# More constant products on TensorE ahead of three kinds of step of a 32-sequence transformer kernel

## The chip, the cores and the metric

The kernel runs on one core of a Trainium2 chip. The metric is the device time of one execution in microseconds. PE stands for TensorE, DVE for VectorE, ACT for ScalarE, POOL for GpSimd and SP for SyncE, whose queue issues most transfers. A bank is one of the eight PSUM banks of 128 partitions by 512 fp32 numbers, into which PE writes and from which DVE and ACT read.

## The reference, cut to what matters

32 sequences of 128 tokens of width 128 pass through four layers, all in fp32. Each layer adds an attention with 16 heads of 8 to the residual, and then a mixture:

```python
x = x + _L0_xattn_ref(_layernorm(x), ctx, ctx, ...)     # causal, keys and values from the context
x = x + _L0_ffn_ref(_layernorm(x), ...)                 # 8 experts, top 2, relu
x = x + _L1_xattn_ref(_layernorm(x), ctx, ctx, ...)     # no mask
x = x + _L1_ffn_ref(_layernorm(x), ...)                 # 8 experts, top 2, gelu
x = x + _L2_xattn_ref(_layernorm(x), ctx, ...)          # causal self-attention, cross-attention, ffn
x = x + _L2_ffn_ref(_layernorm(x), ...)                 # 8 whole attentions, gated
x = x + _L3_xattn_ref(_layernorm(x), ctx, ctx, ...)     # window of 64, rotated
x = x + _L3_ffn_ref(_layernorm(x), ...)                 # 8 experts, top 2, silu
...
scores = jnp.einsum('bhqd,bhkd->bhqk', qh, kh) / jnp.sqrt(jnp.float32(DK))
attn = jax.nn.softmax(scores, axis=-1)
ctx = jnp.einsum('bhqk,bhkd->bhqd', attn, vh)
return merged @ Wo.T + bo
```

## The kernel before, in words

The sequences are cut into two streams of 16, and each stream works through its sequences in 8 pairs. Phase A is layer 0's attention over the pairs and then its mixture; phase B is the same for layer 1; phase C takes each pair through layer 2 (causal self-attention "L2a", cross-attention "L2b", a dense block, eight gated attentions) and layer 3's attention, and ends with layer 3's mixture. Between phases each stream sends its tokens to the experts through DRAM.

Every engine's program is written as one generator per stream that yields named steps. `choose_order` (L150) merges the two generators on PE by the cost and the delay that each yield states, and the other engines follow the same list (`follow`). So each engine runs a fixed order in which the two streams alternate, and an instruction that waits holds up all behind it on its engine, the other stream's too. The stated costs and delays are the same before and after the change.

An attention of one pair goes as follows. The normed tokens are turned (`turn_normed`, L367), the queries are projected, and `attend` (L414) forms the scores of both sequences, of which DVE takes row maxima (`mx`, L1594). For each sequence `scores_t` (L436) forms the transposed scores in the four "t" banks and adds the maxima (L453), ACT takes the exponential of each bank (`ex`, L1130), and `weigh` (L458, products at L463) multiplies the weights with the values into one "g" bank: 16 products in four bands, each band after its own exponential. ACT copies that bank out (`oT`), PE turns it (`turn_sums`, L472), DVE divides (`att_tok`). `weigh(0)` is the first weighing of an attention, `weigh(1)` the second. The order of a stream's steps is: scores_t(0), weigh(0), scores_t(1), turn_sums(0), weigh(1), turn_sums(1). Then `attention` (L499) turns att_tok, ACT copies the result (`attT`), and `by_token` (L384) multiplies it with the output weights: the output product, which DVE adds to the residual.

The "tail" of a pair is the gate of the mixture that follows its attention. It is computed during the next pair: `tail_turn` (L395) waits for the normed tokens `tail_tok` and turns them. In layer 1 it stands ahead of `turn_normed`, in the other layers behind it.

Banks come from rings. `open_bank` (L346) takes the next bank of a ring and waits until its last content has been read; `filled` signals the readers; `taken` waits for a reader. Everything here uses ring "g", banks 4 to 7.

`turn_normed` already multiplies constants: after it has opened its bank and before it waits for the normed tokens, it multiplies a bf16 identity with the stored masks (128 rows by 512 columns) into that bank 4, 6, 8 or 10 times. The results are never read, since the turn that follows overwrites them. These products stand at L372.

Of the kernel before, what the change touches and what calls it, by code (L numbers as in the profile page):

```python
# [14 lines left out]
P = 128  # L15
NSEQ = 32
NB = 2
# [164 lines left out]
def build(nc, A, out, totals):  # L182
    with ExitStack() as ctx:
        def sb(name, shape, dt=F32):
            return ctx.enter_context(nc.sbuf_tensor(name, shape, dt))

        def two(name, shape, dt=F32):
            return [sb(f"{name}{s}", shape, dt) for s in range(STREAMS)]
# [23 lines left out]
        ident = sb("ident", [P, P])  # L212
        identb = sb("identb", [P, 2, P], BF16)
        masks = sb("masks", [P, 4, P], BF16)
# [14 lines left out]
        h_tok, hh_tok, tail_tok = (two(n, [P, NB, P]) for n in ("h_tok", "hh_tok", "tail_tok"))  # L229
# [12 lines left out]
        att_tok, attT = two("att_tok", [P, NB, P]), two("attT", [P, NT])  # L242
# [69 lines left out]
        def W(name):  # L312
            return wproj[:, PROJ.index(name), :]
# [13 lines left out]
        def seq(b):  # L327
            return slice(b * P, (b + 1) * P)

        def chunk(c):  # L330
            return slice(c * P, (c + 1) * P)
# [5 lines left out]
        def _(pe):  # L337
# [3 lines left out]
            for p in range(HP):  # L341
                mm = nc.tensor.matmul(bank[6][0:NE, 0:P], vbias[:, p, :], W(f"Eo{p}"), start=p == 0, stop=p == HP - 1)
# [3 lines left out]
            def open_bank(ring, *key):  # L346
                i, n = banks.fill(ring, key)
                if w.new(f"taken{i}", n - 1):
                    pe.wait_ge(sem[f"taken{i}"], n - 1)
                return bank[i]  # L350

            def filled(mm, *key):
                mm.then_inc(sem[f"filled{banks.fills[key][0]}"], 1)

            def taken(*key):
                i, n = banks.fills[key]
                if w.new(f"taken{i}", n):
                    pe.wait_ge(sem[f"taken{i}"], n)

            def stream(s):  # L360
                def turn(k, src, what, width=P):
                    ps = open_bank("g", *k, what)
                    for b in range(NB):
                        mm = nc.tensor.transpose(ps[0:width, seq(b)], src[:, b, :], ident[:])
                    filled(mm, *k, what)

                def turn_normed(k, idle, src=h_tok[s]):  # L367


                    ps = open_bank("g", *k, "hT")  # L370
                    for n in range(idle):
                        nc.tensor.matmul(ps[:], identb[:, 0, :], masks[:], start=True, stop=True)  # L372
                    pe.wait_ge(sem[f"ln_ready{s}"], w.next(f"ln_ready{s}"))
                    for b in range(NB):
                        mm = nc.tensor.transpose(ps[:, seq(b)], src[:, b, :], ident[:])
                    filled(mm, *k, "hT")

                def project(k, what, *products):
                    ps = open_bank("g", *k, what)
                    for n, (weight, src) in enumerate(products):  # L380
                        mm = nc.tensor.matmul(ps[:, n * NT:(n + 1) * NT], W(weight), src[:], start=True, stop=True)  # L381
                    filled(mm, *k, what)

                def by_token(k, what, weight, src, n, rows_=P):  # L384
                    ps = open_bank("g", *k, what)
                    for b in range(NB):
                        mm = nc.tensor.matmul(ps[:, b * n:(b + 1) * n], src[0:rows_, seq(b)], weight,  # L387
                                              start=True, stop=True)
                    filled(mm, *k, what)

                def keys_values(k, key, value, rot=False):
                    project(k, "k", (key, ctxT[s]), *([(key + "s", ctxT[s])] if rot else []))
                    by_token(k, "v", W(value), ctxT[s], P)

                def tail_turn(t):  # L395
                    pe.wait_ge(sem[f"tail_ready{s}"], w.next(f"tail_ready{s}"))
                    turn(t, tail_tok[s], "tT")

                def tail_logits(t):
                    taken(*t, "tT")  # L400
# [13 lines left out]
                def attend(k, mask, rot=False, tail=None):  # L414
# [42 lines left out]

                    def weigh(b):  # L458
                        ps = open_bank("g", *k, "o", b)
                        for j in range(BANDS):  # L460
                            taken(*k, "sT", b, j)
                            for i in range(HB):
                                mm = nc.tensor.matmul(ps[32 * i:32 * i + D + 1, j * P:(j + 1) * P],  # L463
                                                      vaug[s][:, b, HB * j + i, :], ex[s][:, j, i, :],
                                                      start=True, stop=True)
                        filled(mm, *k, "o", b)
# [32 lines left out]
                def attention(k, mask, q, value_out, rot=False, tail=None, delay=0.3):  # L499
                    taken(*k, "hT")  # L500
                    project(k, "q", (q, hT[s]), *([(q + "s", hT[s])] if rot else []))
                    yield "q", 0.9 if rot else 0.45, 3.0 if rot else 2.0
                    yield from attend(k, mask, rot, tail)
                    taken(*k, "oT", NB - 1)
                    turn(k, att_tok[s], "attT")
                    yield "att", 0.25, 0.5
                    taken(*k, "attT")
                    by_token(k, "out", W(value_out), attT[s], P)
                    yield "out", 0.45, delay

                def last_tail(t):
                    tail_turn(t)
                    yield "tail turn", 0.25, 0.7
                    tail_logits(t)
                    yield "tail gate", 0.1, 3.0
                    ranks(t)
                    yield "tail ranks", 0.3, 0.0
                    yield "plan", 0.0, 14.0
# [155 lines left out]
                for i in range(PAIRS):  # L674
                    tail = (s, i - 1, "A") if i else None
                    pe.wait_ge(sem[f"c_in{s}"], 16 * (i + 1))
                    turn((s, i), c_st[s], "ctxT")
                    yield "load", 0.25, 0.8
                    k = (s, i, "L0")
                    taken(s, i, "ctxT")  # L680
                    keys_values(k, "L0k", "L0v")
                    yield "kv", 0.9, 2.0
                    turn_normed(k, 4)
                    if tail is not None:
                        tail_turn(tail)
                    yield "turns", 0.5, 0.6
                    yield from attention(k, 0, "L0q", "L0o", tail=tail)
# [5 lines left out]
                for i in range(PAIRS):  # L693
                    tail = (s, i - 1, "B") if i else None
                    k = (s, i, "L1")
                    pe.wait_ge(sem[f"ctx_in{s}"], w.next(f"ctx_in{s}", 16))
                    keys_values(k, "L1k", "L1v")
                    yield "kv", 0.9, 3.0 if i else 9.0
                    if tail is not None:
                        tail_turn(tail)  # L700
                    turn_normed(k, 4)
                    yield "turns", 0.5, 0.6
                    yield from attention(k, None, "L1q", "L1o", tail=tail)
# [5 lines left out]
                for i in range(PAIRS):  # L709
                    tail = (s, i - 1, "C") if i else None  # L710
                    k = (s, i, "L2a")
                    turn_normed(k, 4)
                    if tail is not None:
                        tail_turn(tail)
# [6 lines left out]
                    k = (s, i, "L2b")  # L721
# [10 lines left out]
                    k = (s, i, "F")  # L732
# [5 lines left out]
                    for c in range(0, CH, 2):  # L738
                        ps = open_bank("s1", *k, "h", c)
                        for j in range(2):  # L740
                            mm = nc.tensor.matmul(ps[:, j * NT:(j + 1) * NT], wf["wf1"][:, chunk(c + j)], hT[s][:],
                                                  start=True, stop=True)
# [4 lines left out]
                    for b in range(NB):  # L747
                        ps = open_bank("s2", *k, "y", b)
                        for c in range(CH):
                            mm = nc.tensor.matmul(ps[:, 0:P], hid[s][:, 0, c, seq(b)], wf["wf2"][:, chunk(c)],  # L750
                                                  start=c == 0, stop=c == CH - 1)
# [4 lines left out]
                    k = (s, i, "E")  # L756
# [5 lines left out]
                    k = (s, i, "L3")  # L762
# [9 lines left out]
                for i in range(PAIRS):  # L772
                    yield "last", 0.0, 6.0

            order.extend(choose_order([stream(s) for s in range(STREAMS)]))

        @block.sync
# [1206 lines left out]
```

## Time and profile before

| | |
|---|---|
| median of 3 runs | 3387.08 us (3380.86 to 3398.59) |
| the profiled execution's own time | 3388.41 us |
| its span in the profile | 3386.6 us |
| PE busy | 2822.5 us (83%) |
| DVE busy | 1971.3 us (58%) |
| ACT busy | 1444.0 us (43%) |
| mean granted TensorE clock | 0.925 of 2.4 GHz |
| PE products of constants, records in the trace (L372) | 648 |

Layer 0's attention fills about the first 360 us of the span, layer 1's the stretch around 500 to 890 us, with the mixtures of one stream beside the attention of the other at the joints; phase C's pairs fill 1210 to 3000 us, and the last mixture the rest. Times in the views are microseconds from the span's start. A granted clock of 1.00 is 2.4 GHz, of 0.50 is 1.2 GHz; a stretch that shows a value between mixed the two. Some matmul records are missing from the trace: of the 736 constant products that the program has, 648 are recorded.

### The profile page before, as it was taken

The numbers are of one execution on the slowest core, as the hardware profiler recorded it, in microseconds if no ns is written. First come the engines' busy times: TensorE is split into PE (matmuls) and PEld (weight loads), VectorE is DVE, ScalarE is ACT, GpSimd is POOL, SyncE is SP. The second block draws the span as 40 slices with busy tenths as digits, with TensorE's granted clock in tenths as the row PEclk, the third lists the DMA queues.
The fourth block names the chain that finished last, engine by engine and source line by source line (L and its number), as shares of the span: only waits on it lengthen the run. The fifth ranks groups of instructions, "written<-read, shape, count | busy, mean of one in ns | idle before, by whom it ended". The sixth has DMA issues, their size and how long they took to land.

```text
span 3386.6 us, 63910 instructions
## 1 busy us (share of the span) xinstructions
PE 2822.5 (83%) x24218; PEld 2069.5 (61%) x24306; DVE 1971.3 (58%) x6642; ACT 1444.0 (43%) x3218; POOL 635.2 (19%) x853
## 2 busy tenths in 40 slices
PE   5888988866797988988988988988988988987962
PEld 2444766644575965756756756756756756756852
DVE  2566445467544456666666666666667666655442
ACT  1444434343575844434434434434434434435621
POOL 0122112233312011111111111111111111111043
PEclk7888998977898999999999999999999999998987
DMA  7300646400474600000000000000000000003464
GB/s 258 116 23 23 190 144 194 149 23 25 152 216 138 208 11 8 2 9 8 3 9 7 3 9 7 3 9 7 3 9 7 3 9 4 3 4 109 136 197 126
DMA packets 146511, 217.08 MB, mean 64 GB/s; under 512 B 20376, under 2 KB 99232, under 8 KB 146080
## 3 DMA queue, kind: packets, MB, share of 16 engines
q1 hardware_dynamic: 133920, 187.80, 18.3%
q0 software_dynamic: 12288, 25.19, 2.4%
q8 instruction: 196, 3.21, 0.4%
q14 instruction: 107, 0.88, 0.1%
HBM read 159.83 MB, written 53.08 MB: 63 GB/s over the span
## 4 chain that ended last, share of the span: by engine, by line
PE 56%; DVE 19%; ACT 13%; issue 4%; DMA 4%; POOL 2%; SPq 2%; POOLq 0%; DVEq 0%; ACTq 0%
PE bank L594 6%; ACT ex L1130 5%; PE bank L443 5%; PE bank L610 5%; PE bank L381 4%; DVE mx L1594 4%; PE bank L536 4%; PE bank L387 3%; PE bank L544 3%; PE bank L463 3%; PE bank L447 3%; DMA expert<-in_moe 3%; PE bank L453 3%; PE bank L426 2%; PE bank L432 2%
## 5 line engine op out<-in xcount | busy, mean ns | idle before, releaser
L1130 ACT ACTIVATE ex<-bank 128x512 f32<-128x512 f32 x896 | 483.7, 601 | 628.7 <-PE bank L453 433.1
L1594 DVE TENSOR_REDUCE mx<-bank 128x4 bf16<-128x512 f32 x640 | 408.3, 684 | 103.7 <-PE bank L432 54.5
L943 POOL TENSOR_TENSOR rstd<-vare,power 128x2 f32<-128x2 f32 x192 | 135.7, 707 | 1409.4 <-DVE vare L1387 1409.4
L536 PE MATMUL bank<-qm,expert 128*128 128x128 f32 x1872 | 257.5, 281 | 33.1 <-DMA expert<-in_moe 30.9
L1009 POOL TENSOR_TENSOR oT<-oT 128x128 f32<-128x128 f32 x256 | 118.7, 464 | 834.9 <-DVE oT L1710 834.9
L610 PE MATMUL bank<-ev,ex 128*128 128x65 f32 x2048 | 266.1, 273 | 0.4 <-ACT ex L1130 0.4
L952 POOL DMA_INDIRECT sent<-tail_tok,pos x192 | 191.3, 997 | 381.9 <-DVE pos L1522 338.3
L610 PEld LDWEIGHTS bank<-ev,ex 128*128 128x128 f32 x2048 | 257.3, 192 | 8.4 <-DVE mx L1594 2.1
L536 PEld LDWEIGHTS bank<-qm,expert 128*128 128x128 f32 x1872 | 231.6, 194 | 50.1 <-DMA expert<-in_moe 42.1
L381 PE MATMUL bank<-hT,wproj 128*128 128x256 f32 x736 | 231.1, 410 | 16.0 <-ACT hT L1093 8.3
L426 PE MATMUL bank<-km,qb 32*128 32x512 bf16 x640 | 138.0, 439 | 127.4 <-DVE mx L1594 37.1
L443 PE MATMUL bank<-qm,kf 32*128 32x512 f32 x1280 | 210.2, 715 | 29.6 <-ACT ex L1130 12.8
L544 PE MATMUL bank<-expert,hid 128*128 128x128 f32 x1560 | 215.6, 277 | 8.3 <-ACT ex L1130 3.9
L1698 DVE TENSOR_REDUCE emax<-bank 128x4 bf16<-128x512 f32 x256 | 174.9, 686 | 63.8 <-PE bank L585 62.9
L453 PEld LDWEIGHTS bank<-identb,mx 128*128 128x128 bf16 x2560 | 156.6, 100 | 86.4 <-issue 55.3
L594 PE MATMUL bank<-qm,ek 128*128 128x256 f32 x768 | 204.5, 390 | 3.3 <-ACT ex L1130 2.7
L544 PEld LDWEIGHTS bank<-expert,hid 128*128 128x128 f32 x1560 | 193.6, 192 | 12.6 <-ACT ex L1130 6.6
L1586 DVE RECIPROCAL rden<-bank 128x16 f32<-128x16 f32 x160 | 41.0, 256 | 272.8 <-PE bank L472 271.1
L463 PE MATMUL bank<-ex,vaug 128*9 128x128 f32 x5120 | 176.9, 276 | 8.5 <-DVE mx L1594 6.4
L453 PE MATMUL bank<-identb,mx 128*128 128x128 bf16 x2560 | 175.9, 223 | 9.0 <-DVE mx L1594 9.0
L372 PE MATMUL bank<-masks,identb 128*128 128x512 bf16 x648 | 169.4, 398 | 7.6 <-issue 3.3
L426 PEld LDWEIGHTS bank<-km,qb 32*128 32x128 bf16 x640 | 33.5, 93 | 204.1 <-issue 142.8
(208 smaller groups left out, 5266.6 us busy)
## 6 DMA issues: line engine op xcount, KB each, us to landing
expert<-in_moe SPq DMA_DIRECT2D x78, 578.0 KB, 4.6
expert<-in_moe SPq DMA_DIRECT2D x78, 512.0 KB, 4.4
expert<-in_moe SPq DMA_DIRECT2D x78, 384.0 KB, 3.8
sent<-zeros SPq DMA_DIRECT2D x8, 2560.0 KB, 9.1
ex<-sent SPq DMA_DIRECT2D x234, 64.0 KB, 3.3
answered<-qm SPq DMA_DIRECT2D x234, 64.0 KB, 3.9
ctxT<-ctx_kept SPq DMA_DIRECT2D x32, 128.0 KB, 2.1
wproj<-in_wproj SPq DMA_DIRECT2D x1, 3328.0 KB
```

The source lines that it names most:

```text
L381: mm = nc.tensor.matmul(ps[:, n * NT:(n + 1) * NT], W(weight), src[:], start=True, stop=True)
L426: mm = nc.tensor.matmul(ps[i][:], qb[s][r, seq(b)], km[s][r, :, seq(b)], start=True, stop=mask is None)
L443: nc.tensor.matmul(ps[j][:], kf[s][band_rows(j), seq(b)], qm[s][band_rows(j), :, seq(b)], start=True, stop=False)
L453: mm = nc.tensor.matmul(ps[j][:, i * P:(i + 1) * P], mx[s][:, b, h:h + 1].to_broadcast([P, P]), identb[:, 1, :], start=False, stop=i == HB ...
L463: mm = nc.tensor.matmul(ps[32 * i:32 * i + D + 1, j * P:(j + 1) * P], vaug[s][:, b, HB * j + i, :], ex[s][:, j, i, :], start=True, stop=True)
L536: mm = nc.tensor.matmul(ps[:, chunk(c)], expert[s][:, t % SLOTS, chunk(c)], t_turned[s][:, t % 2, :], start=True, stop=True)
L544: mm = nc.tensor.matmul(ps[:, 0:P], t_hid[s][:, t % 2, chunk(c)], expert[s][:, t % SLOTS, 512 + c * P:512 + (c + 1) * P], start=c == 0, st ...
L594: nc.tensor.matmul(out_[:, :, i, :], ek[p % 3][s][:, i, seq(b)], eq[s][p % 3][:, :, seq(b)], start=i == 0, stop=False)
L610: mm = nc.tensor.matmul(ps[:, i * (HE + 1):(i + 1) * (HE + 1)], ex[s][:, u % 4, i, :], ev[s][:, p % 2, b, i % 2, :], start=True, stop=True)
L952: nc.gpsimd.indirect_dma_start(sent[s][:], bass.IndirectOffsetOnAxis(ap=pos[s][:, i, j:j + 1], axis=0), tail_tok[s][:, j // 2, :], None).t ...
L1130: give(nc.scalar.activation(ex[s][:, i], ps[:].rearrange("p (i q) -> p i q", i=4), ACT.Exp, scale=SCALE), *key)
L1594: give(nc.vector.tensor_reduce(mx[s][:, b, HB * i:HB * i + HB], ps[:].rearrange("p (i k) -> p i k", i=HB), AX.X, ALU.max), *k, "s", b, i)
```

## The change

It moves the constant products into a function of their own, with the identity itself, repeated four times along the columns, as the moving operand in place of the masks, and issues them at three more places, each time into the bank that the step itself overwrites next, once that bank is open and before the step's own wait:

- 4 ahead of every second weighing (80 of them, in all five attentions of a pair's way): 320 products;
- 2 ahead of every output product (48, in layers 0, 1 and 3): 96 products;
- 6 ahead of the turn of a tail in layer 1, but for the last pair's (14): 84 products.

The output product opens its bank before it waits for `attT` now, and the tail turn opens its bank before it waits for `tail_tok`; both did it the other way round. The other constants keep their number.

```diff
+                def constants(ps, idle):
+                    for n in range(idle):
+                        nc.tensor.matmul(ps[:], identb[:, 0, :], identb[:, 0, :].unsqueeze(1).to_broadcast([P, 4, P]),
+                                         start=True, stop=True)
+
                 def turn_normed(k, idle, src=h_tok[s]):
                     ps = open_bank("g", *k, "hT")
-                    for n in range(idle):
-                        nc.tensor.matmul(ps[:], identb[:, 0, :], masks[:], start=True, stop=True)
+                    constants(ps, idle)
                     pe.wait_ge(sem[f"ln_ready{s}"], w.next(f"ln_ready{s}"))
...
-                def tail_turn(t):
+                def tail_turn(t, idle=0):
+                    ps = open_bank("g", *t, "tT")
+                    constants(ps, idle)
                     pe.wait_ge(sem[f"tail_ready{s}"], w.next(f"tail_ready{s}"))
-                    turn(t, tail_tok[s], "tT")
+                    for b in range(NB):
+                        mm = nc.tensor.transpose(ps[:, seq(b)], tail_tok[s][:, b, :], ident[:])
+                    filled(mm, *t, "tT")
...
                     def weigh(b):
                         ps = open_bank("g", *k, "o", b)
+                        if b == NB - 1:
+                            constants(ps, 4)
                         for j in range(BANDS):
                             taken(*k, "sT", b, j)
...
                     yield "att", 0.25, 0.5
+                    ps = open_bank("g", *k, "out")
+                    constants(ps, 2)
                     taken(*k, "attT")
-                    by_token(k, "out", W(value_out), attT[s], P)
+                    for b in range(NB):
+                        mm = nc.tensor.matmul(ps[:, seq(b)], attT[s][:, seq(b)], W(value_out), start=True, stop=True)
+                    filled(mm, *k, "out")
...
                     if tail is not None:
-                        tail_turn(tail)
+                        tail_turn(tail, 6)
                     turn_normed(k, 4)
```

What PE's order was in layer 0, from the transposed scores of one stream's second sequence (L453) to the projection of the other stream's keys (L381); `c_st` is the context of the next pair:

```order
L453 MATMUL bank<-identb,mx 128x128 x16
L472 MATMUL bank<-ident,oT_0 128x128 x4
L387 MATMUL bank<-wproj,attT 128x128 x2
L364 MATMUL bank<-ident,c_st 128x128 x2
L463 MATMUL bank<-ex,vaug 9x128 x16
L381 MATMUL bank<-ctxT,wproj 128x256
```

The same place of PE's order now, with the lines of the changed kernel (L371 are the constants, L521 the output product, L473 the weighing):

```order
L461 MATMUL bank<-identb,mx 128x128 x16
L482 MATMUL bank<-ident,oT_0 128x128 x4
L371 MATMUL bank<-identb 128x512 x2
L521 MATMUL bank<-wproj,attT 128x128 x2
L364 MATMUL bank<-ident,c_st 128x128 x2
L371 MATMUL bank<-identb 128x512 x4
L473 MATMUL bank<-ex,vaug 9x128 x16
L385 MATMUL bank<-ctxT,wproj 128x256
```

Two and four constants have come in, one output product and one second weighing apart; nothing else has moved there.

In layer 1, PE's order was this from one stream's keys and values (L381, L387) over the tail turns and normed turns of both streams to the first scores (L426):

```order
L387 MATMUL bank<-wproj,ctxT 128x128 x2
L364 MATMUL bank<-ident,tail_tok 128x128 x2
L372 MATMUL bank<-masks,identb 128x512 x4
L375 MATMUL bank<-ident,h_tok 128x128 x2
L381 MATMUL bank<-hT,wproj 128x256
L364 MATMUL bank<-ident,tail_tok 128x128 x2
...
L426 MATMUL bank<-km,qb 128x512 x2
```

Now it is this (L404 is the tail turn, L379 the normed turn):

```order
L391 MATMUL bank<-wproj,ctxT 128x128 x2
L371 MATMUL bank<-identb 128x512 x6
L404 MATMUL bank<-ident,tail_tok 128x128 x2
L371 MATMUL bank<-identb 128x512 x4
L379 MATMUL bank<-ident,h_tok 128x128 x2
L385 MATMUL bank<-hT,wproj 128x256
L371 MATMUL bank<-identb 128x512 x6
...
L434 MATMUL bank<-km,qb 128x512 x2
```

Six constants stand ahead of each tail turn, where none stood; those ahead of the normed turns are where they were. On ACT, DVE, POOL and SP the same instructions stand in the same order.

## Rows read from the trace of the kernel before

**Rows 1.** The page: PE's busy time, its clock in 40 slices

```profile
PE 2822.5 (83%) x24218; PEld 2069.5 (61%) x24306; DVE 1971.3 (58%) x6642; ACT 1444.0 (43%) x3218; POOL 635.2 (19%) x853
PEclk7888998977898999999999999999999999998987
```

**Rows 2.** Busy time by stage: stage, length, busy per engine (instructions), granted clock, DMA

```profile
50.00:360.00 310.00, 250.17 (x2179) 134.42 (x2188) 189.71 (x701) 119.08 (x260) 65.52 (x73) 0.84 0.22 75
660.00:890.00 230.00, 144.69 (x1409) 92.15 (x1414) 151.30 (x556) 82.29 (x178) 82.12 (x89) 0.74 0.12 38
1210.00:3000.00 1790.00, 1597.33 (x13379) 1158.94 (x13436) 1169.15 (x3778) 723.03 (x1566) 287.21 (x445) 0.96 0.02 6
```

**Rows 3.** PE's groups: busy, mean ns of one | idle time before them, releasers

```profile
L463 PE MATMUL bank<-ex,vaug 128*9 128x128 f32 x5120 | 176.9, 276 | 8.5 <-DVE mx L1594 6.4
L387 PE MATMUL bank<-wproj,attT 128*128 128x128 f32 x192 | 34.6, 307 | 16.5 <-ACT attT L1089 16.5
L364 PE MATMUL bank<-ident,tail_tok 128*128 128x128 f32 x96 | 23.7, 334 | 52.3 <-DVE tail_tok L1393 52.3
```

**Rows 4.** Timeline, constants in layer 2 and broadcast masks: start, duration, instructions

```profile
1536.61 1.03 PE L372 MATMUL bank<-masks,identb 128*128 128x512 bf16 x4
1537.48 0.38 PE L375 MATMUL bank<-ident,h_tok 128*128 128x128 f32 x2
...
1550.02 1.04 PE L447 MATMUL bank<-masks,identb 128*128 128x512 bf16 x4
```

**Rows 5.** Timeline, weights loaded for a constant in layer 1

```profile
721.36 0.15 PEld L372 LDWEIGHTS bank<-masks,identb 128*128 128x128 bf16 x1 [0.28 <-issue]
```

**Rows 6.** The chain that ended last, whole span, by line

```profile
by line: PE bank L594 5.8%; ACT ex L1130 5.5%; PE bank L443 5.4%; PE bank L610 5.1%; PE bank L381 4.3%; DVE mx L1594 4.2%; issue 4.1%; PE bank L536 3.8%; PE bank L387 3.3%; PE bank L544 3.2%; PE bank L463 3.0%; PE bank L447 2.8%; DMA expert
```

**Rows 7.** Timeline of PE in layer 2, an output product, a second weighing, a later turn

```profile
1530.04 0.71 PE L387 MATMUL bank<-wproj,attT 128*128 128x128 f32 x4 [1.10 <-ACT attT L1089]
1530.68 1.06 PE L463 MATMUL bank<-ex,vaug 128*9 128x128 f32 x32
1532.46 0.65 PE L472 MATMUL bank<-ident,oT 128*128 128x128 f32 x4 [0.72 <-ACT oT L1089]
...
1563.63 0.41 PE L364 MATMUL bank<-ident,ex 128*64 128x128 f32 x2 [1.02 <-DVE ex L1401]
```

**Rows 8.** Timeline of PE in layer 0, an output product and a second weighing

```profile
231.16 0.61 PE L387 MATMUL bank<-wproj,attT 128*128 128x128 f32 x4
...
231.92 1.06 PE L463 MATMUL bank<-ex,vaug 128*9 128x128 f32 x32
...
235.61 0.44 PE L364 MATMUL bank<-ident,att_tok 128*128 128x128 f32 x2 [1.12 <-DVE att_tok L1587]
```

**Rows 9.** Timeline of PE in layer 1, tail turns

```profile
545.87 0.44 PE L364 MATMUL bank<-ident,tail_tok 128*128 128x128 f32 x2 [0.90 <-DVE tail_tok L1393]
...
720.02 0.69 PE L364 MATMUL bank<-ident,tail_tok 128*128 128x128 f32 x2 [6.48 <-DVE tail_tok L1393]
...
724.32 0.64 PE L364 MATMUL bank<-ident,tail_tok 128*128 128x128 f32 x2
```

**Rows 10.** Stretches at and before a low clock, columns as in rows 2

```profile
281.00:285.70 4.70, 2.55 (x15) 1.48 (x13) 3.43 (x15) 3.02 (x8) 1.22 (x2) 1.00 0.04 14
285.70:299.40 13.70, 11.07 (x33) 5.26 (x34) 8.46 (x26) 1.80 (x6) 0.00 (x0) 0.50 0.03 10
759.00:763.50 4.50, 2.85 (x18) 1.97 (x16) 4.11 (x20) 1.24 (x3) 2.07 (x4) 1.00 0.09 30
763.50:773.90 10.40, 5.96 (x17) 3.66 (x19) 8.59 (x36) 1.75 (x6) 6.26 (x8) 0.51 0.18 44
1469.00:1473.50 4.50, 2.42 (x20) 1.62 (x18) 3.50 (x10) 0.38 (x1) 3.47 (x5) 1.00 0.09 23
1473.50:1480.40 6.90, 5.83 (x20) 1.65 (x19) 4.29 (x13) 0.60 (x2) 0.37 (x1) 0.51 0.06 16
```

**Rows 11.** Timeline of PE inside the last but one of these

```profile
1473.37 0.42 PE L426 MATMUL bank<-km,qb 32*128 32x512 bf16 x2 [1.34 <-DVE logit L1463]
```

## The prediction

> **What bounds the kernel now.** I read the page first. PE is busy 83% of the span, DVE 58%, and nothing else comes near [rows 1]; the slices of the clock show it below full speed mostly in the first quarter. The table by stage says where: in layer 0's attention the granted clock is 0.84 with PE busy 250.17 of 310 us, in layer 1's 0.74 with 144.69 of 230, in phase C 0.96 with 1597.33 of 1790 [rows 2]. So phase C is close to bound by PE, layer 1 is bound by the handing over between PE, DVE and ACT, and layer 0 lies between. Then the groups of PE, for the three steps that get constants: what does PE wait for just ahead of them? For the weighings 8.5 us over 5120 records, that is nothing; for the output products 16.5 us; for the tail turns 52.3 us [rows 3]. Then the chain of waits: 3.0% of the span lies on weighings (L463) [rows 6]. Last the timeline around one place of each kind [rows 7 to 9], and around stretches of low clock [rows 10, 11].
>
> A constant product can do two things. Where PE waits it costs nothing, and keeps PE active. Where PE does not wait it delays everything behind it in PE's fixed order, for both streams. So each place is asked whether a wait is there, and then what the clock may give back.
>
> **Price of a constant.** Four take from 1536.61 to 1537.48, 0.87 us, so 0.217 us each at 2.4 GHz [rows 4]. At 1.2 GHz one takes 0.43 us: its weight load of 0.15 us comes after 0.28 us without a load [rows 5]. The new operand is a broadcast; four products with broadcast masks show 1.04 us where four constants show 1.03 [rows 4], so that swap costs nothing. The bank is no new wait: the step waited for it before, and it is only asked for ahead of the step's other wait. No other engine's order changes.
>
> **Second weighings, 80 times 4 constants.** In the timeline PE goes straight from the step before into the weighing: no wait stands at 1530.68 or 231.92 [rows 7, 8]. The exponentials were done while PE turned sums or worked for the other stream. So nearly every one of the 80 starts 0.87 us later. What that does to the end is read from the chain. Of 176.9 us of weighing [rows 3], 3.0% of 3386.6 = 101.6 us lie on the chain [rows 6], 57%. Taking second weighings as the first, 46 of 80 lie on it. There a delay passes on in full, since the chain is lengthened by it and no other path can shorten that: 46 x 0.87 = 40 us. At 1530.68, for instance, ACT's copy and PE's next turn, which waited 0.72 us for it, both move back by 0.87 us [rows 7]. The other 34 have some slack. At 1563.63, right behind a second weighing, PE waits 1.02 us for another step's DVE work, which hides 0.87 us entirely [rows 7]. In layer 0, at 231.92, the next wait is 1.12 us [rows 8], but it ends on this very stream's att_tok, so it moves too. Bounds are 0 and 34 x 0.87 = 30 us; I take 10, nearer the lower end, because a place like that ahead of 1563.63 comes back in each round of layer 2. Sum: 50 us, between 40 and 70.
>
> **Output products, 48 times 2.** Their 0.43 us fit where PE waits for ACT's attT: 1.10 us at 1530.04 [rows 7]. All such waits come to 16.5 us [rows 3]; at about 0.75 us each that is 22 of 48. The other 26 stand like that at 231.16, where the other stream fills the gap and no wait is left [rows 8]: 26 x 0.43 = 11 us if all are on the chain, 0 if none. I take 8, nearer the upper end, as in layer 0 the residual and through it the next norm hang on this product.
>
> **Tail turns of layer 1, 14 times 6.** Six take 1.30 us at the high clock, 2.6 at the low. At 720.02 PE waits 6.48 us, and they are hidden. Where the other stream's mixture runs, the wait is 0.90 us, as at 545.87, and 0.40 us sticks out; some six are like that, 2 us. The other stream's tail turn in layer 1, 724.32, has no wait at all [rows 9]: with three such, 4 to 8 us, as the clock then is. Sum 8 us, between 2 (those without a wait being off the chain) and 10.
>
> So without the clock the change costs 50 + 8 + 8 = 66 us, between 42 and 91.
>
> **What the clock gives back.** Time at 1.2 GHz is (1 - clock) / 0.5 of a stage: 99 us of layer 0, 120 of layer 1, 143 of phase C [rows 2]. In such stretches PE is busy 11.07 of 13.7 us, 5.96 of 10.4 and 5.83 of 6.9 [rows 10]. Doubling the clock halves that, so what can be gained at most is 99 x 0.81 / 2 = 40, 120 x 0.57 / 2 = 34 and 143 x 0.84 / 2 = 60 us, 134 in all. How much is near added constants? The clock fell at 285.70 after 4.70 us in which PE was busy 2.55, and at 763.50 after 4.50 with 2.85 [rows 10]; in both an output product is among the steps, so 0.43 us would come in. The fall at 1473.50, after 2.42 of 4.50 us [rows 10], is one that comes back in every round of phase C, and the longest wait in it, 1.34 us, is that of a score step [rows 11], where the change puts nothing. So phase C, with nearly half of what there is to gain, is not aimed at. Of layers 0 and 1 I take a quarter of 74: 18 us. This is the softest term; its ends are 0 and 134.
>
> The rows and a rule of the skill part here. In the rows the clock falls at 1473.50 after waits of at most 1.34 us [rows 11]. The Trainium skill (TensorE: Matmul & The Clock Gate, "Why this matters for your kernels") has it that long idle gaps between bursts of matmuls are to be avoided, since they bring the clock down. By that rule alone only layer 1's long tail waits would matter; if some three stretches like that at 763.50 (5.96 us busy) went, the gain would be 9 us in place of 18, and the sum 9 us higher.
>
> **Sum.** The profiled execution took 3388.4 us, 1.3 above the median of 3387.1. 3388.4 + 66 - 18 = 3436, and I say 3436 us: 1.4% slower. A measurement of this kernel can tell about 0.5%, 17 us.
>
> **Rivals.**
> *The clock pays, faster (0.13).* The denser order holds the clock up where it now falls, in layers 0 and 1 and also in half of phase C's falls, because the added work shifts its rounds: 74 + 30 = 104 us back, 3388 + 66 - 104 = 3350. It decides from 66 + 17 = 83 us given back, which is more than layers 0 and 1 hold together. For it speaks that layer 1's clock is only 0.74; against it, that PE there is busy 0.57 of the low-clock time, so the clock isn't what layer 1 waits for, and that phase C's falls lie elsewhere. The skill's page, in the same section, advises to keep TensorE busy without a break, which is this rival's case; by it 3350 would be the result.
> *Cost and gain cancel, no change (0.17).* All falls of layers 0 and 1 go (74 us), phase C's stay: 3388 + 66 - 74 = 3380.
> *The full price (inside slower).* Everything is on the chain and no fall is spared: 3388 + 91 = 3479. It wants the weighings' slack to be used up, as at 231.92.
> *The change doesn't do what it says.* The order shows all 500 products in place, so I give it nothing.
>
> **How the numbers follow.** Slower by over 0.5% 0.70, within 0.5% 0.17, faster 0.13. The likeliest case by itself runs from 3388 + 42 - 30 = 3400 to 3479. The range has to reach into the other cases: from 3378, which takes in the cancelling case, to 3479; what is left out is most of the faster rival and a little above.
>
> **What would show it.** In the new profile the constants' group counts some 500 more, and its line has about 1% of the chain or more (40 us of 3436). The weighings' idle time stays where it is, near 8.5 us. Output products and tail turns wait less, and that is the part that was free. Phase C's stage is some 30 us longer at a clock of still 0.96 (three second weighings and one output product for each of 16 pairs, 48 of the 80 and 16 of the 48); layer 0's clock is up by a few hundredths from 0.84, layer 1's from 0.74. I am wrong if phase C's clock goes to 0.98 or more, if layer 0 and layer 1 get to 0.95 and each gets shorter, or if the constants don't show on the chain although the weighings start later.

## The result, and the profile after

The changed kernel took 3442.26 us (median of 4 runs, 3436.72 to 3450.29), the kernel before 3383.97 us in the same comparison (4 runs): ratio 1.0166, 95% interval 1.0128 to 1.0203, 58 us slower. The profiled execution of the changed kernel took 3436.72 us with a span of 3434.9 us, 48.3 us more than that of before. It was the quickest of its four, and that of before [rows 1] lay above its median, so the two traces show some 10 us less than the medians.

The page of the changed kernel, engines and clock:

```profile
PE 2911.8 (85%) x24806; PEld 2101.1 (61%) x24806; DVE 1973.1 (57%) x6642; ACT 1444.5 (42%) x3218; POOL 634.7 (18%) x853
PEclk8898998988898999999999999999989999999987
```

PE is busy 89 us longer than in [rows 1] (a part of this is that the trace of before lacks 88 constant products and this one lacks none), DVE and ACT as long as before. Busy time by stage follows (columns as in [rows 2]); the stages are cut at the same ACT instructions as there:

```profile
52.90:367.30 314.40, 260.27 (x2263) 138.19 (x2264) 190.20 (x701) 119.48 (x260) 65.20 (x73) 0.88 0.22 72
672.60:906.00 233.40, 161.53 (x1492) 95.66 (x1492) 151.46 (x557) 82.59 (x179) 80.88 (x87) 0.82 0.12 37
1233.30:3051.70 1818.40, 1634.29 (x13630) 1172.31 (x13631) 1169.77 (x3778) 723.09 (x1566) 287.09 (x445) 0.97 0.02 6
```

Layer 0 is 4.4 us longer, layer 1 3.4 us, phase C 28.4 us. What lies ahead of layer 0, between the stages and behind phase C makes up the other 12 us. The clock is higher in layers 0 and 1, and yet each stage is longer.

The groups of PE that answer to [rows 3], and the constants:

```profile
L371 PE MATMUL bank<-identb 128*128 128x512 bf16 x1236 | 325.0, 395 | 1.7 <-DVE vaug L1444 1.7
L473 PE MATMUL bank<-ex,vaug 128*9 128x128 f32 x5120 | 172.9, 273 | 8.0 <-DVE mx L1608 6.4
L521 PE MATMUL bank<-wproj,attT 128*128 128x128 f32 x192 | 32.7, 295 | 6.5 <-ACT attT L1103 6.2
L404 PE MATMUL bank<-ident,tail_tok 128*128 128x128 f32 x96 | 21.9, 314 | 41.0 <-DVE tail_tok L1407 40.9
```

Ahead of weighings PE still waits 8 us, all of it ahead of first ones; of the 8.5 us before, 0.6 stood ahead of second ones, told apart by their place in PE's order. So next to none of the 320 constants there stands in a wait. Output products wait 6.5 us where they waited 16.5, tail turns 41.0 where they waited 52.3: 21 us of waiting were filled. The constants' idle time of 1.7 us, released by DVE's read of a bank (vaug), is a wait for the bank that now comes ahead of the step.

The chain that ended last, by line:

```profile
by line: PE bank L608 5.4%; PE bank L451 5.3%; PE bank L624 5.1%; PE bank L371 4.9%; PE bank L385 4.5%; DVE mx L1608 4.3%; ACT ex L1144 4.2%; PE bank L550 4.0%; PE bank L473 3.8%; issue 3.7%; PE bank L558 3.3%; PE bank L461 3.0%; PE bank L4
```

The constants are 4.9% of it, 168 us; before, their line was not among the first of its list [rows 6], and its pieces add up to 55 us. Weighings rose from 3.0% to 3.8%. ACT's exponentials fell from 5.5% to 4.2%, from 186 to 144 us. So the delay runs on PE. The 42 us fewer of exponentials suggest that a part of it lies beside work of ACT that was the longer path before.

One place in phase C shows the price. It is the same one as in [rows 7]; timeline of PE in the changed kernel, columns as there:

```profile
1556.27 0.59 PE L371 MATMUL bank<-identb 128*128 128x512 bf16 x2
1557.54 0.71 PE L521 MATMUL bank<-wproj,attT 128*128 128x128 f32 x4 [0.67 <-ACT attT L1103]
1558.08 1.03 PE L371 MATMUL bank<-identb 128*128 128x512 bf16 x4
1559.04 1.06 PE L473 MATMUL bank<-ex,vaug 128*9 128x128 f32 x32
1560.82 0.66 PE L482 MATMUL bank<-ident,oT 128*128 128x128 f32 x4 [0.72 <-ACT oT L1103]
...
1589.82 1.03 PE L371 MATMUL bank<-identb 128*128 128x512 bf16 x4
1590.78 1.06 PE L473 MATMUL bank<-ex,vaug 128*9 128x128 f32 x32
1591.79 0.41 PE L364 MATMUL bank<-ident,ex 128*64 128x128 f32 x2
```

The weighing starts 1.50 us after the output product, where it was 0.64: 0.86 us later. The turn of its sums follows 1.78 us after the weighing, as before, behind the same wait of 0.72 us for ACT's copy. So the whole 0.86 us is handed on here. The two constants ahead of the output product took 0.43 us out of its wait, 1.10 before and 0.67 now, at no cost. At 1590.78 the other kind of place is seen: the turn behind that weighing waited 1.02 us [rows 7] and waits no more.

The tail turns of layer 1 in the changed kernel, at the place of 720.02 in [rows 9]:

```profile
728.01 1.47 PE L371 MATMUL bank<-identb 128*128 128x512 bf16 x6 [1.71 <-DVE vaug L1444]
732.36 0.44 PE L404 MATMUL bank<-ident,tail_tok 128*128 128x128 f32 x2 [2.88 <-DVE tail_tok L1407]
...
735.83 1.88 PE L371 MATMUL bank<-identb 128*128 128x512 bf16 x6
737.55 0.38 PE L404 MATMUL bank<-ident,tail_tok 128*128 128x128 f32 x2
```

The wait of 6.48 us has become 1.71 us for the bank, six constants and 2.88 us for the tokens. The other stream's tail turn has no wait, as at 724.32, and its six constants stick out.

### The profile page after: what moved, and what is told of

Read it like the earlier page. It is cut to its first block, busy times and chain, and to the rows that moved or that the text cites. A ratio compares the mean times of both kernels' runs of the same rounds, so it can differ in the third digit from the quotient of the medians.

```text
span 3434.9 us, 64942 instructions
## 1 busy us (share of the span) xinstructions
PE 2911.8 (85%) x24806; PEld 2101.1 (61%) x24806; DVE 1973.1 (57%) x6642; ACT 1444.5 (42%) x3218; POOL 634.7 (18%) x853
## 4 chain that ended last, share of the span: by engine, by line
PE 60%; DVE 18%; ACT 11%; DMA 4%; issue 4%; POOL 2%; SPq 1%; POOLq 0%; DVEq 0%; ACTq 0%
PE bank L608 5%; PE bank L451 5%; PE bank L624 5%; PE bank L371 5%; PE bank L385 4%; DVE mx L1608 4%; ACT ex L1144 4%; PE bank L550 4%; PE bank L473 4%; PE bank L558 3%; PE bank L461 3%; PE bank L455 3%; PE bank L391 3%; DMA expert<-in_moe 2%; PE bank L434 2%
## 5 line engine op out<-in xcount | busy, mean ns | idle before, releaser
L371 PE MATMUL bank<-identb 128*128 128x512 bf16 x1236 | 325.0, 395 | 1.7 <-DVE vaug L1444 1.7
L371 PEld LDWEIGHTS bank<-identb 128*128 128x128 bf16 x1236 | 122.8, 101 | 107.5 <-issue 18.5
L473 PE MATMUL bank<-ex,vaug 128*9 128x128 f32 x5120 | 172.9, 273 | 8.0 <-DVE mx L1608 6.4
```

The source lines that it names most:

```text
L371: nc.tensor.matmul(ps[:], identb[:, 0, :], identb[:, 0, :].unsqueeze(1).to_broadcast([P, 4, P]), start=True, stop=True)
```

## Experiments

The kernel before ran beside each group of them; its medians were 3382.50 us for the first four, 3385.72 us for the next four and 3382.07 us for the last three. All diffs are against the changed kernel.

### One kind of place at a time

Second weighings alone:

```diff
-                    constants(ps, 2)
+                    constants(ps, 0)
...
-                        tail_turn(tail, 6)
+                        tail_turn(tail, 0)
```

> Only the 4 constants ahead of every second weighing stay; output products and tail turns have none. My theory (the second weighings carry the loss, since PE does not wait there and 57% of weighing lies on the chain): 40 to 60 us slower than before, some 3435. Rival (their delay falls into slack, and the loss comes from the products and the tail turns that stand without a wait): within 15 us of before.

Measured: 3435.72 us, ratio 1.0152 (1.0134 to 1.0170), 53 us slower.

Output products alone:

```diff
-                            constants(ps, 4)
+                            constants(ps, 0)
...
-                        tail_turn(tail, 6)
+                        tail_turn(tail, 0)
```

> Only the 2 constants ahead of every output product stay. My theory: 8 us of delay against some 6 us of clock given back, so within 10 us of before. Rival (the uncovered products sit on the chain through the residual and the next norm, and the clock gives nothing): 10 to 20 us slower.

Measured: 3386.56 us, ratio 1.0016 (1.0004 to 1.0029), 4 us slower. The group of the output products:

```profile
L521 PE MATMUL bank<-wproj,attT 128*128 128x128 f32 x192 | 33.0, 297 | 6.4 <-ACT attT L1103 6.1
```

Tail turns alone:

```diff
-                            constants(ps, 4)
+                            constants(ps, 0)
...
-                    constants(ps, 2)
+                    constants(ps, 0)
```

> Only the 6 constants ahead of layer 1's tail turns stay. My theory: 8 us of delay where no wait stands, some 10 us of clock given back in layer 1, so within 10 us of before, and layer 1's clock between 660 and 890 us up from 0.74 to about 0.80. Rival (the constants only delay, the clock stays): 8 to 18 us slower with the clock at 0.74. Rival (the clock is what layer 1 waits for): 15 to 30 us faster.

Measured: 3382.13 us, ratio 0.9998 (0.9986 to 1.0010). The groups of the tail turns and of the constants, and layer 1 as in [rows 2]:

```profile
L371 PE MATMUL bank<-identb 128*128 128x512 bf16 x820 | 213.3, 401 | 2.1 <-DVE vaug L1444 2.1
L404 PE MATMUL bank<-ident,tail_tok 128*128 128x128 f32 x96 | 21.7, 312 | 39.3 <-DVE tail_tok L1407 39.1
662.90:888.60 225.70, 150.41 (x1462) 93.10 (x1462) 151.39 (x556) 82.65 (x178) 82.05 (x88) 0.81 0.13 39
```

Layer 1 is 4.3 us shorter than before, at a clock of 0.81 against 0.74. This kernel also has the new operand for every constant and opens the banks of output products and tail turns early, so these two changes cost nothing that shows in its median.

The three add up to 53 + 4 + 0 = 57 us, against 58 for the change. The change's own interval reaches from 43 to 69 us; within it the parts add up, and nearly all of the loss is the second weighings'. Each of the other two filled 10 us or more of waits, and neither made the kernel faster.

### Twice the constants at the second weighings

```diff
-                            constants(ps, 4)
+                            constants(ps, 8)
```

> The changed kernel with 8 constants ahead of every second weighing in place of 4. My theory: the second four cost as much as the first or a little more, since what slack there was is used up: 45 to 70 us slower than the change, 3490 to 3510. Rival (a part of the cost was a one-time loss of order, and the clock rises with more constants): less than 30 us slower than the change.

Measured: 3506.02 us, ratio 1.0365 (1.0345 to 1.0385), 123.5 us slower, 65 us beyond the change's 58. Its chain, by line:

```profile
by line: PE bank L371 7.0%; PE bank L608 5.5%; PE bank L451 5.4%; PE bank L624 4.9%; PE bank L385 4.4%; ACT ex L1144 4.1%; PE bank L473 4.0%; PE bank L550 3.9%; issue 3.6%; DVE mx L1608 3.6%; PE bank L558 3.3%; PE bank L461 3.1%; PE bank L3
```

320 more constants at 0.217 us are 69 us, so the second four pass on 94% of their time, where the first four passed on 53 of 69, 77%. The executions of the changed kernel spread over 14 us, so that the second four cost more is suggested and not shown. The chain fits it: the exponentials, whose share fell with the first four, stay at 4.1%, as if the first four had used up the slack.

### Which second weighings cost

Those of causal self-attention (16 of 80), and in another kernel those of cross-attention and layer 3 (32 of 80), with no constants at output products and tail turns:

```diff
-                        if b == NB - 1:
+                        if b == NB - 1 and k[2] == "L2a":
...
-                        if b == NB - 1:
+                        if b == NB - 1 and k[2] in ("L2b", "L3"):
```

> Constants (4) only ahead of the second weighings of L2a, 16 of the 80; none at output products and tail turns. In the trace of before, the weighing of L2a is followed by a wait of PE for another step (1.02 us at 1563.63, and one of 0.90 us for h_tok at 1496.31). My theory (a delay costs where the chain runs through it): within 5 us of before, nominally 0. Rival (every second weighing costs alike): 16/80 of the 53 us that all of them cost, 11 us slower.

> Constants only ahead of the second weighings of L2b and of layer 3, 32 of the 80. My theory: these lie on the chain with no wait behind them, 32 x 0.87 = 28 us slower than before, 22 to 32. Rival (all alike): 32/80 of 53, 21 us. Together with the kernel with L2a alone: 0 and 28 against 11 and 21.

Measured: the 16 took 3391.97 us, ratio 1.0018 (1.0005 to 1.0031), 6 us slower, between the theory and the rival. The 32 took 3410.79 us, ratio 1.0071 (1.0058 to 1.0084), 25 us slower. For one weighing that is 0.39 and 0.78 us; the other 32 of the 80, in layers 0 and 1, are left with 53 - 6 - 25 = 22 us, 0.69 us each, if these parts add up too. The 16 are the place with slack, behind which a wait of 1.02 us stood. What they cost is no steady delay. Two rounds of phase C with constants at these 16, one after the other, columns as in [rows 2]:

```profile
1752.40:2003.70 251.30, 224.33 (x1910) 163.50 (x1908) 165.66 (x538) 102.07 (x223) 41.45 (x64) 0.99 0.02 6
2003.70:2261.00 257.30, 231.19 (x1926) 165.23 (x1924) 165.87 (x538) 103.02 (x223) 42.32 (x65) 0.95 0.02 6
```

The same two rounds of the kernel before:

```profile
1743.30:1995.40 252.10, 223.99 (x1893) 163.28 (x1899) 165.90 (x538) 102.09 (x223) 41.36 (x64) 0.97 0.02 6
1995.40:2248.50 253.10, 226.50 (x1911) 164.56 (x1917) 165.96 (x538) 103.09 (x224) 42.28 (x65) 0.97 0.02 7
```

At a clock of 0.99 a round is 0.8 us shorter than before, at 0.95 it is 4.2 us longer. So in this execution the delay itself was hidden, and the loss came with falls of the clock at other times than before. The 12 executions say the same: five with a clock of 0.929 or more took 3382 to 3388 us, about as before, and seven with 0.927 or less took 3391 to 3402 us. Why the constants move the falls was not settled.

### The first weighings instead

```diff
-                        if b == NB - 1:
+                        if b == 0:
                             constants(ps, 4)
```

with no constants at output products and tail turns.

> 4 constants ahead of every first weighing, none at second weighings, output products or tail turns: 320 products as in the run with second weighings alone (+53 us). Theory A (a delay counts where the weighing lies on the chain of waits; the chain of before holds somewhat more first weighings, 56 us of them against 47 us): 45 to 65 us slower, 1.013 to 1.019. Theory B (first weighings have a turn of sums and a transposed score step between them and the next step that waits, so that slack hides most): under 20 us, below 1.006.

Measured: 3447.92 us, ratio 1.0200 (1.0185 to 1.0214), 66 us slower, 0.82 us for each weighing. Theory A holds, at a size 1 us above its range, whose end lies inside the interval; B falls. The groups:

```profile
L371 PE MATMUL bank<-identb 128*128 128x512 bf16 x1056 | 274.3, 396 | 6.5 <-DVE mx L1608 6.5
L473 PE MATMUL bank<-ex,vaug 128*9 128x128 f32 x5120 | 173.5, 275 | 0.6
```

The 6.4 us that the weighings waited [rows 3] stand ahead of the constants now: they lie before the step's wait for the exponentials, where a product into its bank can't fill them.

### No constants at all

The 736 ahead of the normed turns are left out too:

```diff
-                    for n in range(idle):
+                    for n in range(0):
```

> No constants anywhere, those ahead of the normed turns left out too. Theory A (the constants of before stand in waits and hold the clock where PE bounds the time): clock clearly under 0.925, some 0.87, and 30 to 80 us slower than before. Theory B (the clock is worth little, as the kernels with constants at output products and tail turns alone suggest): a lower clock, but within 20 us of before. Theory C (they cost more than they bring): faster than before by over 15 us.

Measured: 3454.81 us, ratio 1.0202 (1.0189 to 1.0215), 69 us slower. Its stages, as in [rows 2], cut at the same ACT instructions:

```profile
50.10:371.00 320.90, 254.25 (x2141) 135.53 (x2142) 189.85 (x701) 119.33 (x260) 65.68 (x73) 0.77 0.22 72
667.90:894.10 226.20, 139.61 (x1378) 89.47 (x1378) 151.31 (x556) 82.42 (x179) 82.11 (x88) 0.71 0.13 39
1210.80:3061.70 1850.90, 1564.84 (x12903) 1149.41 (x12904) 1169.89 (x3777) 724.15 (x1566) 287.67 (x445) 0.91 0.02 6
```

Phase C is 60.9 us longer at 0.91 against 0.96, layer 0 10.9 us longer at 0.77 against 0.84, and layer 1 3.8 us shorter at 0.71 against 0.74. On balance the older constants, which stand ahead of normed turns, earn 69 us. That layer 1 is shorter doesn't show that its clock is worth nothing, since constants stood on the chain there. The chain of the kernel before, from 660 to 890 us:

```profile
by line: DVE mx L1594 10.8%; PE bank L443 9.6%; PE bank L453 7.6%; PE bank L463 6.8%; ACT qm L1119 5.6%; ACT ex L1130 5.4%; DVE x_tok L1451 4.7%; PE bank L426 4.7%; issue 4.6%; PE bank L372 4.0%; DVE stats L1374 3.8%; PE bank L387 2.7%; PE 
```

The constants (L372) are 4.0% of these 230 us, 9 us of delay that went when they were left out. The advice of the Trainium skill (TensorE: Matmul & The Clock Gate, "Why this matters for your kernels") to keep TensorE busy without a break is borne out in phase C by these rows. At the second weighings PE had no break to fill, and the products only cost time there.

### Constants only in waits

2 at output products of layer 1, 4 at those of layer 3 for the first stream, 4 at the second weighings of causal self-attention, 12 at the five tail turns of layer 1 with a long wait:

```diff
-                        if b == NB - 1:
+                        if b == NB - 1 and k[2] == "L2a":
...
-                    constants(ps, 2)
+                    constants(ps, 2 if k[2] == "L1" else 4 if k[2] == "L3" and s == 0 else 0)
...
-                        tail_turn(tail, 6)
+                        tail_turn(tail, 12 if (s == 0 and i >= 4) or (s == 1 and i == 4) else 0)
```

> Constants only where the trace of before shows a wait at least as long: 2 at layer 1's output products, 4 at the first stream's output products of layer 3 (1.10 us), 4 at L2a's second weighings, 12 at layer 1's tail turns with waits of 2.9 us and more. My theory: no delay, and what clock is given back in waiting stretches brings little: 0 to 10 us faster than before, with the clock at 0.935 or more. Rival (the clock pays where it costs nothing): 15 to 30 us faster. Rival (what hides them goes away once the order shifts): 5 to 15 us slower.

Measured: 3382.72 us, ratio 0.9986 (0.9977 to 0.9995), at a clock of 0.936 on average against 0.9305 before. This is my theory's case, and the only interval here that lies below 1, by 0.05 to 0.23%. Then the same without the weighings' constants:

> Constants only where the trace of before shows PE waiting, and none at a weighing: 2 ahead of layer 1's output products, 4 ahead of the first stream's output products in layer 3, 12 ahead of the tail turns of layer 1 with a long wait. The run before it had the same and 4 constants at 16 second weighings of causal self-attention, 0.9986; these 16 alone had cost 6 us. Theory A (the costs add): 5 to 12 us faster than the kernel before, 0.9965 to 0.9985. Theory B (the weighings' constants were hidden, and held up the clock beside the others): the same as before, 0.999 to 1.001.

Measured: 3377.52 us, ratio 0.9991 (0.9982 to 1.0000), in theory B's range, with the end of theory A's inside the interval: no gain that can be told from none. Its layer 1 and its phase C, as in [rows 2]:

```profile
654.40:876.60 222.20, 152.85 (x1492) 93.15 (x1492) 151.12 (x556) 82.32 (x179) 81.96 (x88) 0.83 0.13 40
1198.10:2987.80 1789.70, 1592.88 (x13463) 1154.43 (x13464) 1168.36 (x3779) 722.59 (x1566) 287.19 (x445) 0.98 0.02 6
```

Layer 1 is 7.8 us shorter than before, at 0.83 against 0.74. The kernel ahead of this one and the one behind it have the same constants there, and each took 222.8 us at 0.82. So layer 1 does gain where the constants stand in waits.

Then, on top of that, came more constants at normed turns of phase C:

```diff
-                    turn_normed(k, 4)
+                    turn_normed(k, 6 if s else 4)
...
-                    turn_normed(k, 10, hh_tok[s])
+                    turn_normed(k, 13, hh_tok[s])
...
-                    turn_normed(k, 10, hh_tok[s])
+                    turn_normed(k, 14 if s else 10, hh_tok[s])
...
-                    turn_normed(k, 8)
+                    turn_normed(k, 12)
```

> As the kernel without constants at the weighings, and more of them at the normed turns of phase C that still wait in the trace of before: layer 3's 12 in place of 8 (waits of 0.9 to 1.0 us), cross-attention's 13 in place of 10 (0.8 to 1.3 us), the dense block's 14 in place of 10 for the second stream (1.1 us), causal self-attention's 6 in place of 4 for the second stream (0.5 us). Theory A (in phase C a wait that is filled keeps the clock up): phase C's granted clock goes from 0.96 to 0.98 or more, and phase C is 10 to 40 us shorter; 0.985 to 0.995. Theory B (the falls come from other places, and the fill only takes the waits' place): clock 0.96, 0.997 to 1.001. Slower by 10 us or more if the waits were shorter than the constants.

Measured: 3382.21 us, ratio 1.0006 (0.9995 to 1.0017). Phase C of this kernel, as in [rows 2]:

```profile
1202.80:2988.00 1785.20, 1616.52 (x13599) 1168.61 (x13600) 1168.34 (x3780) 721.75 (x1566) 287.14 (x445) 0.98 0.02 6
```

Neither theory held whole. The clock of phase C is the 0.98 of theory A, but the kernel without the added turns shows 0.98 too; on average over 12 executions of each the whole kernel's clock rose from 0.935 to 0.938. The time is that of theory B: phase C 4.5 us shorter in these two traces, the median 5 us longer. Both traces are the quickest of their twelve executions. PE is busy 24 us longer in the phase, so the added constants seem to take what the clock gives. But for the 0.05 to 0.23% above, no version here is faster than the kernel before by more than the measurement can tell.

### The clock over all executions

Each execution reports its granted clock. The kernel before, 19 executions beside the first four experiments, had 0.932 on average, from 0.925 to 0.938; its profiled execution, on which the prediction rests, had 0.925, as low as the lowest of these. Beside the later groups it had 0.930 on average (23 executions each). The changed kernel had 0.935 (4 executions), second weighings alone 0.9325 (4), output products alone 0.936 (10), tail turns alone 0.934 (10). So the change raised the clock by 0.003 to 0.005, and not by the 0.014 that the two traces show; second weighings raised it by next to nothing.

One stage's clock can differ by 0.05 between two traces whose code for it is the same. Layer 0 of the kernel with constants only in waits, and of the kernel with those of cross-attention and layer 3 alone, both without added constants there:

```profile
49.60:362.70 313.10, 254.59 (x2187) 135.11 (x2188) 189.91 (x701) 119.10 (x260) 65.68 (x73) 0.83 0.22 74
51.80:356.50 304.70, 243.05 (x2187) 132.21 (x2188) 190.06 (x701) 118.96 (x260) 65.67 (x73) 0.88 0.22 74
```

## Why the prediction was right, and where its sizes were off

The forecast of 3436 us and 1.4% slower held; the measured ratio is 1.7%.

**Price of a constant.** Right: four took 0.86 us at the place above.

**Second weighings.** Predicted 50 us, measured 53. The statement that PE comes to them without a wait is shown by the idle time, which stayed at 8 us, all of it ahead of first weighings, and by the handed-on 0.86 us. The way to the sum was less good than the sum, and that it came so near is in part luck. I took the chain's share of first and second weighings to be equal. The pieces of its weighings, summed, hold 56 us of first and 47 us of second ones, so the chain alone gave 47 / 88 x 80 x 0.87 = 37 us for the second and 44 for the first. Measured were 53 and 66. The order is right, both are 43 to 50% above. A chain is one path, and where another is nearly as long, a delay may pass on there too; no run tests this by itself. With 37 us on the chain, the 10 us that I added for weighings off it should have been 16, of a bound of 32. The place with slack that I put forward, causal self-attention, is the cheapest of those measured (0.39 us each) but not free.

**Output products.** Predicted 8 us before the clock, measured 4 with it. The filled waits are as forecast: 10 us fewer.

**Tail turns.** Predicted 8 us before the clock, measured 0 with it, in an interval of about 4 us either way. The places of [rows 9] at 720.02 and 724.32 went as forecast, hidden in the long wait and sticking out in the other stream's turn.

**The clock.** Predicted 18 us given back; this term, "of layers 0 and 1 I take a quarter of 74", was too large. It stands for a quarter of the 219 us of low-clock time in those two layers, 55 us, at 0.34 us for each. Over executions the clock rose by 0.003 to 0.005, which by the prediction's own formula is 20 to 34 us less low-clock time in the whole kernel. What that is worth is an estimate: leaving all constants out cost 69 us for a fall from 0.930 to 0.884, 1.5 us for each 0.001, or 0.22 us for each us at the low clock (more, if the products left out had cost time themselves). The two traces of layer 0 above, 8.4 us apart at 0.83 and 0.88, give about the same. So some 4 to 8 us came back in place of 18: fewer falls were spared, and the busy share seems to make too much of each. With these in place of 18 the prediction's other terms give 58 to 62 us; measured were 58.

The direction by stage came as I said, in part by luck. Layer 0 went from 0.84 to 0.88, but so it did in a kernel with no added constants there. Layer 1's rise from 0.74 is the constants' work: with those of tail turns alone it was 0.81 and the stage 4.3 us shorter, with constants only in its waits 0.83 and 7.8 us shorter. The changed kernel shows 0.82 in a longer stage, since its second weighings and output products stand in layer 1 too.

**Phase C not aimed at.** Right: 28.4 us longer at 0.97, for "some 30 us longer at still 0.96".

**The rivals.** "The clock pays" wanted 83 us given back, and the runs show some 4 to 8. "Cost and gain cancel" fell with it. "The full price" is not reached: 53 of the weighings' 69 us passed on. It is nearly met by the second four constants, 65 of 69. The rule of the Trainium skill about long gaps, by which the tail waits matter most, is borne out in part: with constants at tail turns alone layer 1's clock was 0.81, while the median time of the kernel did not move.

## What to carry to other kernels

Before filling an engine that runs a fixed order, look at the idle time of the step just ahead. Where there is none, most of the filler's duration is handed on, here 0.66 us of 0.87 on average at second weighings and 0.82 at first ones, and the chain's share gave too little for it (37 and 44 us for 53 and 66). Products that only keep the clock up earn their time in waits: the 736 that stood ahead of normed turns earned 69 us on balance, most of it in the stage that PE bounds, and layer 1 became some 7 us shorter with constants in its waits alone. A gain in clock is read over many executions, not from two traces.

## What the runs showed of the hardware that was not expected

One and the same kernel was granted between 0.924 and 0.938 of full clock on average from one execution to the next, with times from 3374 to 3391 us, a spread as large as the clock effect that was looked for. And a stage's time doesn't follow its clock alone: layer 1 took 226.2 us at 0.71 without constants, 230.0 us at 0.74 with those of before, 222.2 us at 0.83 with added ones only in waits and 233.4 us at 0.82 with those of the change (one execution each). What a constant costs where no wait stands weighs against what the clock gives.
